# Loading one matrix through two hardware DMA queues instead of one, in a graph-attention kernel

**Trace summary.** How to read it: one execution, slowest core, us unless ns; L and a number is a source line. 1 busy time by engine, 2 the same in 40 slices (tenths; PEclk the granted TensorE clock), 3 DMA queues, 4 the chain that set the end, 5 groups by cost and what they waited for, 6 DMA issues and landing times.

```text
span 821.4 us, 7669 instructions
## 1 busy us (share of the span) xinstructions
PE 491.8 (60%) x1890; PEld 217.5 (26%) x1890; DVE 545.1 (66%) x2255; ACT 534.1 (65%) x410; POOL 555.9 (68%) x530
## 2 busy tenths in 40 slices
PE   1656356555665567655556566566655766776765
PEld 1323122121221222222222222222221323333754
DVE  6898176666676564685676655684677877796831
ACT  5975676667667576676776766676767677773620
POOL 7720777766566677787666777785667777776770
PEclk9888676887767765778786777765787668867868
DMA  8999999999999999999999999999999999981210
GB/s 346 415 391 429 396 405 410 407 409 413 413 411 410 411 411 408 407 410 410 413 413 412 408 407 410 405 410 405 407 408 408 391 413 389 404 346 37 56 33 4
DMA packets 39724, 301.66 MB, mean 367 GB/s; under 512 B 10682, under 2 KB 17149, under 8 KB 22272
## 3 DMA queue, kind: packets, MB, share of 16 engines
q1 hardware_dynamic: 24032, 277.04, 82.8%
q0 software_dynamic: 15360, 23.88, 8.4%
q10 hardware_dynamic: 288, 0.26, 0.1%
HBM read 303.76 MB, written 8.98 MB: 381 GB/s over the span
## 4 chain that ended last, share of the span: by engine, by line
DMA 63%; issue 15%; DVE 10%; PE 5%; ACT 5%; POOL 1%; DVEq 0%; ACTq 0%
DMA adj_ring<-in_adj_dram 61%; ACT sign_ring L593 3%; DVE near L734 2%; PE words L1399 2%; PE words L1366 1%; POOL near L502 1%; DVE one_hot L703 1%; PE words L1326 1%; ACT h_all L604 1%; DVE cand L748 1%; DMA near<-h_table,near_id 1%; DMA x_all<-in_x_dram 1%; DVE mixed L922 1%; DVE codes L764 0%; DVE h_all L739 0%
## 5 line engine op out<-in xcount | busy, mean ns | idle before, releaser
L593 ACT ACTIVATE sign_ring<-adj_ring,half_neg 128x4096 bf16<-128x4096 int32 x128 | 474.5, 3707 | 212.7 <-DMA adj_ring<-in_adj_dram 207.9
L502 POOL DMA_INDIRECT near<-h_table,near_id x384 | 441.5, 1150 | 192.5 <-issue 109.7
L1326 PE MATMUL words<-sign_ring,pack_w 128*128 128x512 bf16 x1024 | 357.0, 513 | 240.3 <-ACT sign_ring L593 240.3
L1326 PEld LDWEIGHTS words<-sign_ring,pack_w 128*128 128x128 bf16 x1024 | 114.3, 121 | 475.0 <-ACT sign_ring L593 315.6
L748 DVE MAX8 cand<-words 128x8 f32<-128x256 f32 x256 | 91.1, 418 | 183.8 <-PE words L1326 183.8
L922 DVE SCALAR_TENSOR_TENSOR mixed<-near,weight_n,mixed 128x128 f32<-128x128 f32 x406 | 109.0, 345 | 0.0
L513 POOL DMA_INDIRECT near_m<-h_table,id_m x64 | 65.3, 1021 | 19.5 <-issue 19.2
L1318 PE MATMUL words<-place,place_w 128*128 128x512 bf16 x128 | 51.1, 491 | 0.0
L1352 PEld LDWEIGHTS listing<-cand,one_hot 128*128 128x128 f32 x128 | 28.1, 272 | 23.5 <-DVE one_hot L837 14.5
L1308 PE MATMUL listing<-h_all 128*1 128x128 f32 x128 | 19.9, 331 | 23.2 <-ACT h_all L604 23.2
L1352 PE MATMUL listing<-cand,one_hot 128*128 128x34 f32 x128 | 23.7, 320 | 13.5 <-DVE one_hot L837 13.5
(11 more groups left out here) (269 smaller groups left out, 498.7 us busy)
## 6 DMA issues: line engine op xcount, KB each, us to landing
adj_ring<-in_adj_dram SPq DMA_DIRECT2D x128, 2048.0 KB, 18.7
near<-h_table,near_id POOLq DMA_INDIRECT x384, 6.4
h_table<-h_all POOLq DMA_DIRECT2D x4, 1056.0 KB, 15.2
x_all<-in_x_dram SPq DMA_DIRECT2D x4, 1024.0 KB, 9.4
out_dram<-mixed SPq DMA_DIRECT2D x30, 128.0 KB, 19.0
near_m<-h_table,id_m POOLq DMA_INDIRECT x64
out_dram<-mixed ACTq DMA_DIRECT2D x2, 128.0 KB, 5.5
adj_ring<-h_table SPq DMA_DIRECT2D x1, 132.0 KB, 2.3
```

What stands on the lines that cost most here:

```text
L502: pool.indirect_dma_start(out=near[:, p % RING, k, :], out_offset=None, in_=table, in_offset=bass.IndirectOffsetOnAxis(ap=near_id[:, p % I ...
L593: nc.scalar.activation(sign_ring[:, n % 4, :], adj_ring[:, n % 4, :], ACT.Sign, bias=half_neg[:, :], accum_out=degree[:, t, h:h + 1]).then ...
L1326: last = nc.tensor.matmul(at[:, k * BANK:(k + 1) * BANK], pack_w[:, c, :], sign_ring[:, n % 4, o + k * BANK:o + (k + 1) * BANK], start=Fal ...
```

**Starting point.**

| | before |
|---|---|
| median of 3 runs | 826.21 us (822.92 to 826.66) |
| the profiled execution | 823.1 us, span 821.4 us |
| granted clock of TensorE, mean | 0.754 |
| busy: PE, DVE, ACT, POOL | 60%, 66%, 65%, 68% |
| hardware queue q1 (`adj`, `x`, output) | 277.04 MB, 82.8% of 16 engines' span |
| software queue q0 (gathers) | 23.88 MB, 8.4% |
| chain of waits | DMA 63%, issue 15%, DVE 10%, PE 5%, ACT 5% |

**Task.**

```python
h = jnp.maximum(_layernorm(x, axis=-1), 0.0)
s_i = h @ attn[:d]
s_j = h @ attn[d:]
e = jax.nn.leaky_relu(s_i + s_j.T, negative_slope=0.2)
e = e + jnp.where(adj > 0, 0.0, -1000000000.0)
alpha = jax.nn.softmax(e, axis=1)
x = x + alpha @ h
```

**Change tried.** SyncE loads only the first halves (places 0 and 2). ScalarE issues the loads of the second halves (places 1 and 3) on its own hardware queue: those of the tiles 0 and 1 after the first quarter's Relu, that of tile t + 2 right after it has started the sign of tile t's second half. It first waits until that sign is done.

```diff
             def load_pair(p):
-                for s in range(4):
+                for s in (0, 2):
                     if p > 0:
                         sp.wait_ge(signed, 4 * p + s - 3)
-                    sp.dma_start(adj_ring[:, s, :], adj_t[2 * p + s // 2, :, (s % 2) * HALF:(s % 2 + 1) * HALF]) \
-                        .then_inc(adj_in[s], 16)
+                    sp.dma_start(adj_ring[:, s, :], adj_t[2 * p + s // 2, :, 0:HALF]).then_inc(adj_in[s], 16)
...
                     nc.scalar.activation(sign_ring[:, n % 4, :], adj_ring[:, n % 4, :], ACT.Sign, bias=half_neg[:, :],
                                          accum_out=degree[:, t, h:h + 1]).then_inc(signed, 1)
+                    if h == 1 and t + 2 < TILES:
+                        load_second(t + 2)
+
+            def load_second(t):
+                s = 2 * t % 4 + 1
+                if t >= 2:
+                    act.wait_ge(signed, 2 * t - 2)
+                act.dma_start(adj_ring[:, s, :], adj_t[t, :, HALF:N]).then_inc(adj_in[s], 16)
...
             root_quarter(0)
             relu_quarter(0)
+            load_second(0)
+            load_second(1)
             root_quarter(1)
```

**Estimate beforehand.** The prediction took the DMA engines alone, streaming adj at 409 to 411 GB/s, to bound the kernel. It added likely 1 us at the end to 826.2 us, other terms counted as 0: 827 us, 8 in 10 between 817 and 843.

**Effect.** The edit cost 5.0% of the run time.

The changed kernel takes 866.13 us (median of 10 runs, 860.33 to 869.94) against 823.34 us (10 runs, 820.43 to 826.66) for the kernel before on the same chip: a ratio of 1.0505, 95% interval 1.0471 to 1.0539. The prediction, 827 us within 817 to 843, was too low by 39 us. The profiled execution took 862.03 us, span 860.3 us, 38.9 us more than the span before.

What follows compares the result with a forecast made beforehand.

Steps and rivals of the forecast that it cites:

- The engines are never empty in this stretch: Stream of adj, 60 to 600 us: DMA engines alone hold it up at share 1.01, so splitting the bytes changes 0 us.
- ScalarE's issues hide in its idle time: ScalarE during the stream: 64 added issues and sign waits, 0.5 us per half, fit its idle 1.2 to 2.6 us: 0 us.
- At the start the engines stay fed: Start: first second half issued at about 17 us, not 5, but SyncE's queue still holds loads: 0 to 1 us.
- At the end 0 to 3.7 us, likely 1: End: the last two halves may land close together, putting one more 3.7 us sign before the tail.
- The way named for the slower side: Gathers beside the stream: halved turns, some 10 us each, hold up GpSimd 0.5 us per pair: 16 us, so 842 us.

**Why the prediction was wrong.**

**The main cause of the 43 us.** A second full queue of 16 KB packets took turns from the software queue that carries the gathers and the store of `h_table`. With both full, the three queues had 130, 151 and 131 packets in 10 us; the 131 are 4.1 gathers, and GpSimd issued 7.7. Where the backlog stood, gathers landed 21 to 24 us after their issue, where 6.4 us had been the median. VectorE and ScalarE, in order, stood at scores and Exps that needed them, ScalarE signed nothing, no place of the ring came free, and the DMA engines ran dry, that is, had next to nothing to move: 28.9 of the 38.9 us between the two profiled spans. With half the gathers taken out, though, gathers landed in 7.7 us and two queues still took 33.6 us more than one, mostly in longer packets (below). Two changes that leave both queues took the holes away and 0.0284 of the ratio's 0.0505 with them, about 23 us: with the second queue coming in only from tile 8 on, behind the store of `h_table`, the ratio was 1.0418, and with the scoring of `near_m` a pair later as well it was 1.0221, with no dry time left between the first and the last packet of `adj`, where the same delay with one queue gives 0.9980. The two were run on other chips, each against the kernel before on its own. With all of adj on ScalarE's queue alone, each load issued behind the sign that frees its place, the ratio was 0.9997, so neither ScalarE's issues nor its queue by themselves are the cause.

**"The engines are never empty in this stretch, so a second queue has nothing to fill: 0 us."** This is the step that failed. That nothing could be gained was right; the zero was not: from the first to the last packet of adj it took 35.4 us more, 28.9 us of them dry and 6.5 us in transfers. The sum weighed the two queues of adj against each other and left out the third user of the engines, whose share of time was small (8.4%) and whose share of turns was not; the gathers stood only in the prediction's way to the slower side. The engines' share fell from 1.01 to 0.98 and 0.97 in the stretches from 200 to 600 us.

**"ScalarE's issues hide in its idle time: 0 us."** Right, as far as the run with one queue shows: with all 128 loads issued by ScalarE, each behind its sign, the ratio to the kernel before was 0.9997 (0.9976 to 1.0019).

**"At the start the engines stay fed: 0 to 1 us."** Wrong. The loads of adj themselves were fed, and the sign of half 12 (counted from 0) began at 94.2 us (before 95.3 us). But the stores of `h_table` landed in 28.4 us instead of 15.2 us, the first gather began 19 us late, and the engines moved 40 to 47 GB/s from 116 to 124 us. At half 16 the stream was 15.4 us behind.

**"At the end 0 to 3.7 us, likely 1."** Within its range: from the last packet of adj to the last packet of the run 71.9 us passed instead of 68.5 us, 3.4 us more. Whether two halves landing together made it was not tried.

**The way named for the slower side: gathers take some 10 us and hold up GpSimd, 842 us.** The cause was right, and the size and the path were not. With both queues full GpSimd issues on at one gather in 1.30 us, and over the run it is busy 548.1 us (before 555.9 us). It stood in two places: 36.0 us at its first gather, until `h_table` was stored, and 38.5 us over four times (before 4.2 us) at the store of the rows of `near_m`, until VectorE had mixed them. So what was held up first is whoever reads the gathers, and GpSimd behind it. And the landing is not a fixed 10 us: where more are issued than are served, it grows, to 23 us at the end of a group of gathers, and what stands in order behind that group pays. The chance given to a slower result was 0.34, and this way was priced at 842 us, 16 us, where 43 us came. The trace of the kernel before showed that gathers feel the stream, 6.4 us beside it against 2.5 us once it is over, and that one is issued each 1.3 us.

**What stays open.** Packets of adj take somewhat longer with two queues: 0.9% in the changed kernel, 1.8% with both changes (the second queue from tile 8 on, `near_m` scored later) on another chip, and 4.2% with half the gathers on a third. Why, and why more there, was not found: the changed kernel with all its gathers was not run on that third chip, so chip and gathers are not told apart. Both changes together leave 24.5 us between the profiled spans; 10.2 us of them lie in the stream, in these longer packets, and 14.4 us behind it, where late gathers are waited for. That is by the traces alone; no run took them apart.

**What to carry to other kernels.**

Where the DMA engines are full, as here at a share of 1.01, don't expect rate from a second hardware queue; ask who loses turns by it. Count turns, not bytes: hold the packets of the small, late-needed transfers for each microsecond against what they would get as one queue among three. Then look in each in-order engine for the first instruction that reads them, for it is there that a slow gather stopped the stream here, far from the line that was changed.

**What the runs showed of the hardware.**

- With all three queues full each got 130 to 151 packets in 10 us, though a packet of adj takes 0.64 us and the largest of a gather, 4.2 KB, 0.18 us in the mean. The Trainium skill ("DMA: Bandwidth & Descriptors", "Issuing engines are not separate DMA queues") says that issuing from more engines saves only the sequencers' time; all of adj on another queue gave a ratio of 0.9997, which agrees, and spreading it over two gave 1.0505, a loss; there the measurement decides.
- Pieces of 8 KB out of rows of 32 KB ran at 304 GB/s on one queue and 278 GB/s on two, where 16 KB pieces ran at 409 to 411 GB/s in the kernel before. The quickest tenth of the 8 KB packets took 0.309 us or less, half of the 0.611 us of the quickest tenth of the 16 KB ones; the mean on one queue was 0.43 us. Why the others took longer was not found.
- With half the gathers taken out, the 16 KB packets of one queue took 0.664 us, against 0.650 us with all gathers and all of adj on ScalarE's queue on the same chip. So the stream gained little by it: 735.9 us from the first to the last packet of adj against 744.0 us, and the time fell by 0.75% against the kernel before.
